# A two-layer graph network on eight cores: the order of the last stage rearranged on four engines

## The edit

The tiles that become finished in units 22 and 24 (7, and 8 and 9) are finished ahead of that unit's maximum, instead of around its normalisation. GpSimd leaves its program for unit 22 after the last two gathers of neighbours, and goes to the puts at once. Part 1 of the sources has a pause before every second source only. On TensorE the half unit is turned and weighed one step sooner, and the sums of part 0 stand between the values and the projection of tile 12. On VectorE tiles 10 and 11 are finished ahead of the scaling of sums. In the steps of the own rows the kinds of work of different parts are interleaved in another order, and ScalarE's square root has its table loaded by a dummy activation placed earlier.

```diff
--- before.py
+++ after.py
@@ -550,6 +550,8 @@
                             gather_neighbours(u + 3, [0])
                             pool.wait_ge(s_fill, turn["Q", t + 1, 0] + 1)
                             gather_neighbours(u + 3, [1])
+                            if u == NU - 4:
+                                continue
                             pool.wait_ge(s_score, u + 1)
                             gather_neighbours(u + 3, [2])
                             pool.wait_ge(s_fill, turn["U", t + 1, 1] + 1)
@@ -572,18 +574,17 @@
                             gather_neighbours(u + 3, [2])
                             pool.wait_ge(s_z, 2 * u)
                             gather_neighbours(u + 3, [3])
-                    for u in range(NU - 3, NU + 2):
-                        for s in range(NT):
-                            if u == finished(s) + 1:
-                                put_rows(s)
-                                for k in range(OWNT - 2):
-                                    if s == OT + HOLD[k] - 1:
-
-                                        pool.wait_ge(s_scan, NT)
-                                        pool.wait_ge(s_scat, 16 * (s + 1))
-                                        for g in range(NG):
-                                            stand_apart()
-                                            gather_sources(pool, k, slice(g, g + 1))
+                    for s in range(OT + HOLD[0] - 1, NT):
+                        put_rows(s)
+                        for k in range(OWNT - 2):
+                            if s == OT + HOLD[k] - 1:
+
+                                pool.wait_ge(s_scan, NT)
+                                pool.wait_ge(s_scat, 16 * (s + 1))
+                                for g in range(NG):
+                                    if k == 0 or g % 2 == 0:
+                                        stand_apart()
+                                    gather_sources(pool, k, slice(g, g + 1))
 
                     pool.wait_ge(s_scat, 16 * NT)
                     for p in range(OWNT - 2, len(PARTS)):
@@ -898,27 +899,28 @@
                     slot_rows()
                     left_scores()
                     weigh(NU - 2)
+                    turn_probs(NU - 1)
                     values(NT - 2)
-                    turn_probs(NU - 1)
+                    weigh(NU - 1)
                     project(NT - 2)
-                    weigh(NU - 1)
+                    values(NT - 1)
                     for i in turn_units(0):
                         gather_sums(i)
-                    values(NT - 1)
                     project(NT - 1)
-                    for f in range(2):
-                        for i in turn_units(f):
-                            if f:
-                                gather_sums(i)
-                        for i in turn_units(f):
-                            turn_sums(i)
-                        project_sums(f)
+                    for i in turn_units(0):
+                        turn_sums(i)
+                    project_sums(0)
+                    for i in turn_units(1):
+                        gather_sums(i)
+                    for i in turn_units(1):
+                        turn_sums(i)
                     gather_sums(4)
+                    project_sums(1)
                     turn_sums(4)
                     project_sums(2)
                     gather_sums(5)
+                    turn_sums(5)
                     gather_sums(6)
-                    turn_sums(5)
                     turn_sums(6)
                     project_sums(3)
 
@@ -1055,16 +1057,17 @@
                     exponents(NU - 1)
                     weighed(NU - 2)
                     weights(0)
+                    turned_probs(NU - 1)
+                    nc.scalar.activation(unused[:, NT - 1:NT], ones[:, 0:1], ACT.Sqrt)
                     values(NT - 2)
-                    turned_probs(NU - 1)
                     weighed(NU - 1)
                     deviations(len(roots) - 2)
                     values(NT - 1)
-                    for i in turn_units(0):
-                        turned_sums(i)
+                    turned_sums(0)
                     deviations(len(roots) - 1)
+                    turned_sums(1)
+                    weights(1)
                     sigmoid_gates(0)
-                    weights(1)
                     sigmoid_out(0)
                     for i in turn_units(1):
                         turned_sums(i)
@@ -1074,9 +1077,9 @@
                     turned_sums(4)
                     weights(3)
                     sigmoid_gates(2)
-                    weights(4)
                     sigmoid_out(2)
                     turned_sums(5)
+                    weights(4)
                     turned_sums(6)
                     sigmoid_gates(3)
                     sigmoid_out(3)
@@ -1476,15 +1479,20 @@
                         if u + 1 < NU and u + 1 != ahead_of:
                             neighbours(u + 1)
                         if u % 2 == 0:
+                            ending = [s for s in range(NT) if u == finished(s)]
+                            if u >= NU - 4:
+                                for s in ending:
+                                    finish(s)
                             maximum(u)
                             if OT < t + 2 < NT:
                                 scan_edges(t + 2)
-                            ending = [s for s in range(NT) if u == finished(s)]
-                            for s in ending:
-                                scale_rows(s)
+                            if u < NU - 4:
+                                for s in ending:
+                                    scale_rows(s)
                             normalise(u)
-                            for s in ending:
-                                node_terms(s)
+                            if u < NU - 4:
+                                for s in ending:
+                                    node_terms(s)
                             if t + 2 == OT:
                                 neighbours(ahead_of)
                                 scan_segments(OT, range(SEGS))
@@ -1522,35 +1530,35 @@
                                 too_large()
 
 
-                    for i in turn_units(0):
-                        scale_sums(i)
                     finish(NT - 3)
                     finish(NT - 2)
+                    scale_sums(0)
                     residual(NT - 1)
                     moments(NT - 1)
+                    scale_sums(1)
                     finish(NT - 1)
+                    arguments(1)
                     gates(0)
-                    arguments(1)
+                    weights(1)
                     mix(0)
-                    weights(1)
-                    add_residual(0)
                     for i in turn_units(1):
                         scale_sums(i)
+                    add_residual(0)
                     arguments(2)
                     weights(2)
+                    scale_sums(4)
                     gates(1)
                     mix(1)
-                    scale_sums(4)
                     add_residual(1)
                     arguments(3)
                     weights(3)
                     gates(2)
+                    mix(2)
+                    scale_sums(5)
                     arguments(4)
                     weights(4)
-                    mix(2)
-                    scale_sums(5)
+                    add_residual(2)
                     scale_sums(6)
-                    add_residual(2)
                     gates(3)
                     mix(3)
                     add_residual(3)
```

## What the kernel has to compute

```python
def L0(x, adj, Wks, Wqs, Wvs, Wo):            # 8 heads, key size 64
    adj = jnp.maximum(adj, eye)
    q, k, v = (jnp.einsum('nd,hdk->hnk', x, W) for W in (Wqs, Wks, Wvs))
    scores = jnp.einsum('hqk,hmk->hqm', q, k) * 64 ** -0.5
    scores = scores + 0.01 * eye - 1e16 * (1.0 - adj)
    return jnp.einsum('hqm,hmk,hko->qo', jax.nn.softmax(scores, -1), v, Wo)

def L1(x, adj, W_sa, a_sa, W_gcnb, b_gcnb, Wa, ba, Wb, bb):
    type_sum = adj @ x
    attn_a = sigmoid(concat([type_sum, x]) @ Wa.T + ba)
    attn_b = sigmoid(concat([type_sum, x]) @ Wb.T + bb)
    h = x @ W_sa
    scores = (h @ a_sa[0, :256])[:, None] + (h @ a_sa[0, 256:])[None, :]
    e = jnp.where(adj != 0, jnp.exp(-leaky_relu(scores, 0.01)), 0.0)
    x_a = (e / (e.sum(1, keepdims=True) + 1e-5)) @ h
    x_b = adj @ (x @ W_gcnb) + b_gcnb
    return sigmoid(attn_a * x_a + attn_b * x_b)

x = layernorm(x + L0(x, adj, ...))
x = layernorm(x + L1(x, adj, ...))
```

## Where the time went without the edit

| | before |
|---|---|
| time, median of 3 | 359.7 us (358.98 to 360.29) |
| time of the profiled execution | 359.06 us |
| its span, slowest core | 357.4 us |
| spans of the eight cores | 353.0 to 357.4 us |
| PE busy | 299.9 us (84%) |
| DVE busy | 235.6 us (66%) |
| ACT busy | 169.3 us (47%) |
| POOL busy | 198.6 us (56%) |
| L486 POOL MEMSET (the pause) | x48, 555 ns each |
| L132 POOL DMA_INDIRECT (gather of sources) | x26, 1010 ns each |

### One profiled run, no edit

One profiled execution on the slowest core, in us unless ns is written; L12 is line 12 of the kernel. 1 busy time (PEld: TensorE's weight loads), 2 busy tenths in 40 slices (PEclk: granted clock), 3 DMA queues, 4 the chain that ended last, 5 costly groups with the idle time before them and its releaser, 6 DMA issues. The chain is left out here.

```text
span 357.4 us, 7335 instructions; the slowest of 8 cores (353.0 to 357.4 us)
## 1 busy us (share of the span) xinstructions
PE 299.9 (84%) x2632; PEld 257.4 (72%) x2632; DVE 235.6 (66%) x719; ACT 169.3 (47%) x455; POOL 198.6 (56%) x231
## 2 busy tenths in 40 slices
PE   0266698999999999999999999999999999837360
PEld 0255597888888888888988888898889888623130
DVE  6988469379774668778686767857562547555452
ACT  1011035456555754659545665557544775431120
POOL 8039991683975455555555555553525296976400
PEclk9996659999999999999999999999999999985865
DMA  6994896396144523627162352711101011121101
GB/s 188 311 288 116 237 291 179 120 307 229 48 144 149 197 82 76 218 46 231 51 195 84 87 199 45 238 41 54 46 25 30 20 46 59 47 61 48 44 0 54
DMA packets 15641, 44.05 MB, mean 123 GB/s; under 512 B 5492, under 2 KB 8251, under 8 KB 14032
## 3 DMA queue, kind: packets, MB, share of 16 engines
q0 software_dynamic: 8688, 30.40, 28.0%
q1 hardware_dynamic: 6912, 13.13, 12.8%
HBM read 44.58 MB, written 5.58 MB: 140 GB/s over the span
## 5 line engine op out<-in xcount | busy, mean ns | idle before, releaser
L500 POOL DMA_INDIRECT f_xe<-x,f_idx x102 | 104.0, 1019 | 81.0 <-issue 44.8
L665 PE MATMUL f_BS<-f_xeT,f_U 128*128 128x128 f32 x408 | 54.0, 287 | 0.0
L665 PEld LDWEIGHTS f_BS<-f_xeT,f_U 128*128 128x128 f32 x408 | 49.0, 197 | 6.0 <-issue 5.9
L687 PE MATMUL f_BZ<-f_probT,f_xe 128*128 128x128 f32 x408 | 52.1, 281 | 1.1 <-ACT f_crow L1013 1.1
L1166 DVE FIND_INDEX8 f_found<-f_ones,f_adj 128x8 uint32<-128x840 f32 x52 | 52.6, 1027 | 0.0
L1297 DVE TENSOR_REDUCE f_negtop<-f_BS 128x4 f32<-128x512 f32 (+1 forms) x26 | 17.6, 679 | 52.3 <-PE f_BS L665 52.3
L687 PEld LDWEIGHTS f_BZ<-f_probT,f_xe 128*128 128x128 f32 x408 | 47.7, 191 | 4.0 <-ACT f_crow L1013 1.3
L964 ACT ACTIVATE f_prob<-f_BS,f_negtop 128x128 f32<-128x128 f32 x102 | 35.9, 367 | 22.0 <-DVE f_negtop L1297 19.2
L951 ACT ACTIVATE f_U<-f_BT 128x512 f32<-128x512 f32 x52 | 28.6, 606 | 18.0 <-PE f_BT L633 15.8
L647 PE MATMUL f_BX<-f_ident,f_xe 128*128 128x128 f32 x204 | 32.7, 284 | 2.3 <-DMA f_xe<-x,f_idx 2.3
L976 ACT ACTIVATE f_Z<-f_BZ 128x512 f32<-128x512 f32 (+1 forms) x52 | 29.6, 607 | 9.3 <-PE f_BZ L687 5.4
(11 more groups left out here) (224 smaller groups left out, 465.0 us busy)
## 6 DMA issues: line engine op xcount, KB each, us to landing
f_adj<-adj_own SPq DMA_DIRECT2D x2, 1680.0 KB, 18.1
x_table<-f_zeros SPq DMA_DIRECT2D x13, 258.0 KB
f_adj<-adj_own SPq DMA_DIRECT2D x2, 840.0 KB, 7.2
f_xe<-x,f_idx POOLq DMA_INDIRECT x102
f_wq<-Wq SPq DMA_DIRECT2D x1, 512.0 KB, 11.7
f_wkT<-WkT SPq DMA_DIRECT2D x1, 512.0 KB, 12.9
f_wv<-Wv SPq DMA_DIRECT2D x1, 512.0 KB, 6.6
f_wo<-Wo SPq DMA_DIRECT2D x1, 512.0 KB, 9.7
```

Source lines behind the costliest of these rows:

```text
L500: pool.indirect_dma_start(out=xe[:, b, g, :], out_offset=None, in_=dram["x"], in_offset=bass.IndirectOffsetOnAxis(ap=idx_all[:, t, k:k + 1 ...
L665: mm = nc.tensor.matmul(BS[:, g * P:(g + 1) * P], U[t % 2][:, c, k, :], xeT[u % 2][:, c, g, :], start=False, stop=g == n - 1 and c == DC - ...
L687: mm = nc.tensor.matmul(BZ[c][:, g * P:(g + 1) * P], xe[:, u % RING_XE, g, c * P:(c + 1) * P], probT[u % 2][:, g, :], start=True, stop=True)
```

## A guess before measuring

GpSimd's puts and gathers were taken to bound the end, with tile 12's node term limiting the gain: 4.2 us from its put plus 0.8 us in the tail make 5.0 us, so 354.7 us, range 352.3 to 357.2 us.

## On the chip

Change in run time: +1.4%.

The changed kernel takes 365.3 us (median of 4, 363.7 to 371.3) against 359.6 us before on the same chips; the ratio is 1.0137, with a 95% interval of 1.0099 to 1.0175. It is slower by 1.4%.

A forecast was written before the change was run, and what follows sets the result against it.

The forecast's parts named there:

- What bounds the kernel: End of the kernel: GpSimd's indirect transfers, about 1.0 us each, last gathers only after the last put; then about 22 us tail.
- Tile 7 is put 4.8 us sooner: Finished ahead of VectorE's maximum, the tile is ready near 274 and GpSimd puts it near 276.5, 4.8 us sooner.
- Four pauses fewer are 1.7 us for GpSimd, and free: Second gather stream: four dropped pauses give 1.7 us more, GpSimd finishing near 310.5 instead of 316.94 if nothing else bound it.
- Tile 12 is ready near 315.6 us and put 4.2 us sooner: Node term of tile 12 expected near 315.6, its put near 315.7 instead of 319.87, 4.2 us sooner.
- A higher granted clock may help: Last projections: shorter PE gaps might keep the granted clock up, giving another 1 to 2 us.
- The tail gives 0.8 us: Stretch between the last weights and the scaling of unit 6: 2.18 us become about 1.4, 0.8 us less.
- The way in which it could turn out slower: Earlier weighing and finishing hold the loop up, tile 12 ready after 320, earlier gathers slow other engines: about 361 us; slower 0.03.

## Review

### Why the prediction was wrong

The prediction said 354.7 us: GpSimd's chain of puts and gathers sets the end, tiles finished and put earlier bring the last put 4.2 us forward, the tail gives another 0.8 us, and the four dropped pauses are 1.7 us more that nothing can use. Measured were 365.3 us, 1.4% slower.

The main cause is the pauses, the small memsets that keep GpSimd's gathers of part 1 apart. Dropping every second one in part 1, alone in the kernel before, made it slower by 1.06% (interval 0.59 to 1.52%), 364.0 us against 360.2. Putting them back in the changed kernel took it from a ratio of 1.0137 to one of 0.9966 (359.5 us, interval 0.9904 to 1.0029). Nothing else in the change has such an effect: the new order of the engines alone took 361.4 us (1.0043, interval 0.9989 to 1.0097), and with the half unit weighed in its old place but the pauses halved the kernel still took 363.3 us.

Step by step:

- **What bounds the kernel.** Right. Between the loop and the end GpSimd's puts and gathers decide. The early finish of tiles 7 to 9 with its sooner puts, alone in the kernel before, gave a ratio of 0.9894 (interval 0.9814 to 0.9973, from two executions), or 3.8 us against the 4.2 that were forecast for the put.
- **Tile 7 is put 4.8 us sooner.** Right: on cores 0 to 3 the put starts at 273.4 to 276.0 us, 4.9 us sooner on average.
- **Four pauses fewer are 1.7 us for GpSimd, and free.** This is the step that failed. Only GpSimd's own time was costed. A pause also spaces the gathers, and without it TensorE's completion signals come late on the cores of one die, here 0 to 3. In the changed kernel ScalarE waited 2.9 to 4.4 us there for values whose matmuls had been issued; with the pauses back this wait is gone on every core. In the kernel before with half the pauses the wait was 4.6 to 6.8 us on the same cores, at the values of the next tile, as the pairs of gathers fell later against TensorE's work.
- **Tile 12 is ready near 315.6 us and put 4.2 us sooner.** On the four cores without the hold-up the put starts 3.7 us sooner on average (314.7 instead of 317.7 us on core 4), so the size was nearly right. On cores 0 to 3 it starts 0.1 to 4.7 us later (322.0 us on core 3).
- **A higher granted clock may help.** The opposite came: behind TensorE's idle wait the clock was 0.50, the 1.2 GHz level, and the projection of tile 11 took 3.39 us on core 3 and 1.97 us on core 4.
- **The tail gives 0.8 us.** The stretch that was counted did shrink, from 2.18 to 1.44 us. But the sum left out that the projection of tile 1 moved behind the sums of unit 4. TensorE now idles ahead of them and does the projection when the last parts are arriving, so VectorE's last arguments start 2.7 to 5.6 us after the last gather was issued (4.0 to 8.2 us with the pauses back), and not 2.6 to 2.9 us as before. The new order alone left the tail between 34.3 and 36.5 us, against 34.0 to 34.5 before. So instead of 0.8 us less the tail was 0.4 us longer on average on cores 4 to 7, which have no late signals, and up to 2.3 us longer on cores 0 to 3.
- **The way in which it could turn out slower** was named (the earlier gathers slow other engines and tile 12 is ready after 320, 361 us), but as a thing of 3 in 100. Its first half did not happen: with all pauses, the same weighing and the same early finish put tile 12 at 312.5 to 318.3 us. Its second half did, on cores 0 to 3, where tile 12 was put at 318.4 to 322.0 us: gathers slowed another engine. But it was by their spacing and not by coming earlier, for with the pauses back they came as early and that wait was gone.

The sum for core 3 against core 4 in the changed kernel: 0.9 us that it was behind already, 5.0 us of late signal, 1.4 us in the slower projection and what follows it up to the put of tile 12, 0.6 us more for its landing and 2.8 us in the tail make, but for rounding, the 10.6 us between 361.9 and 351.3.

What stays open: why gathers 1.3 us apart do this and gathers 1.7 us apart do not, and why on one die only. The spacing is not all of it: the last ten gathers are 1.3 us apart in every kernel, and yet in the one before the tail is as long on cores 0 to 3 (34.1 to 34.5 us) as on cores 4 to 7 (34.0 to 34.3 us). Nor did the change make the die special: in the kernel before ScalarE's copies of the values between 117 and 223 us already wait 2.0 to 2.5 us on cores 0 to 3 and 1.4 us on cores 4 to 7. On the other chip, where two of the kernels ran, it was cores 4 to 7 that waited longer. The die with the late signals is each time also the one whose trace holds fewer records, in the changed kernel 3,305 to 3,411 semaphore updates per core against 4,756 to 4,771. Whether the recording of the trace has a part in the delay was not tested.

The rows tell that the signal came late. They do not tell whether TensorE stood still or only its signals did, as the ends of its rows are modelled. Also open is how much of the longer tail is due to the place of the projection: with all pauses and that projection put ahead the kernel took 358.3 us (0.9918, interval 0.9883 to 0.9953), but two cores waited 3.6 and 4.9 us for late signals during the last ten gathers, which have no pauses in any of these kernels.

### What to carry to other kernels

A pause, or any idle instruction that seems to do nothing, is to be costed by what it keeps apart, on all engines and all cores, before it is dropped; take it out alone and look at every core, since the average of the busy times will not show it (here GpSimd's busy time fell from 198.6 to 197.1 us and the kernel lost 1.4%). A part that no one waits for has nothing to win, so even a small risk is too much: here GpSimd would have waited for tile 12 anyway. And where calls of one engine are reordered to take work out of a critical stretch, list what moved behind a wait for data as well, for it may become the new last one to finish.

### What the runs showed of the hardware

- Indirect gathers issued in pairs 1.3 us apart (1.0 us of GpSimd and 0.27 us between them) held TensorE's completion signals up by 3 to 7 us on cores 0 to 3; with a pause of 0.55 us before each, 1.72 us apart, there was no such hold-up at these places. The waits began 3.7 to 6.3 us after the first pair, on four cores in each of three kernels: pairs from 298.3 us hit the values issued at 301.7 to 303.7, and pairs from 303.8 those issued at 308.3 to 310.2.
- The Trainium skill, "SBUF — State Buffer" (section "SBUF: two separate sides"), says of engine and DMA ports that "A DMA cannot be slowed by a compute op, and vice versa". Whoever reads it as saying that gathers cost TensorE nothing would take their spacing to be free. Measured was a ratio of 1.0106 from the spacing alone, and the measurement decides. The rule itself is on ports, and no run here shows whether they have a part in it.
- Cores 0 to 3 and cores 4 to 7 answered to it differently, 358.6 and 351.0 us in the median, with mean granted clocks of 0.940 and 0.942. In the kernel before too ScalarE waited longer for TensorE on cores 0 to 3 (2.0 to 2.5 us against 1.4 us for the same copies), while on another chip, with the pauses back and the projection of tile 1 put ahead, it was cores 4 to 7 (2.0 to 2.6 us against 1.4 us).
